# When a chunk's silu is issued: the threshold of three products goes to two

## The chip, the cores and the metric

The kernel runs on one core of a Trainium2 chip. The time is the device time of one execution in microseconds. The engines are TensorE (PE), VectorE (DVE), ScalarE (ACT), GpSimd (POOL) and SyncE (SP); each works through its own list of instructions in order and waits on semaphores for the others.

## The reference

Input x is 2 x 1024 x 128 (two sequences). A feed-forward block with half weight, a recurrence of two layers, and the feed-forward block again:

```
def step(h, uv_t):                                   # the recurrence, 1024 steps, two layers
    gate = sigmoid(u_t)
    cand = tanh(v_t + h @ W_h.T + b_h)
    h_new = gate * cand + (1 - gate) * h
    return h_new, h_new @ W_out.T + b_out

def _ffn(x, gw, uw, dw):                             # one expert, 352 hidden
    return silu(x @ gw.T) * (x @ uw.T) @ dw.T

def ffn(x):                                          # shared expert + 8 experts, top 2 by softmax
    return _ffn(x, shared) + sum(comb[:, e] * _ffn(x, expert[e]) for e in range(8))

x = x + 0.5 * ffn(layernorm(x))                      # half "a"
x = x + recurrent(layernorm(x))                      # two layers
x = x + 0.5 * ffn(layernorm(x))                      # half "b"
```

The recurrence is serial: every one of the 1024 time steps needs the state of the one before, in either layer.

## The kernel before

The work is cut into 16 tiles of 64 time steps (128 tokens). A window is 64 steps long and holds what the engines issue in it. In one step both layers of the recurrence move on, layer 1 by 44 time steps behind layer 0, so there are 1068 steps with recurrence. A step consists of: on PE six small products with 2 columns (L1250, three for each layer, in the last steps one layer alone); on ACT a tanh for each layer (L835, writes feed); on DVE a scan for each layer (L1071, writes hist, the state), and later one addition (L1102, feed) that readies the next step. The next step's small products wait for the scans.

Between these, in program order, the feed-forward block runs. A window of tiles pairs half a of one tile with half b of an earlier one, 256 columns together. Its hidden dimension is worked through in 27 chunks of up to 128 rows (nine experts, three chunks each). One chunk has:

- six passes on PE (L1204, three for gate and three for up, into gu), spread over some steps;
- a silu on ACT (L841), once the six are done;
- two multiplications on DVE (L1022, writes hidden), for half a and for half b;
- a down product on PE for each half (L1228, recorded as two passes each), three chunks behind;
- after each third chunk a gather for each half on DVE (L1041, acc_a and acc_b).

Which step takes what is fixed by a planner in the kernel's own text. deal() spreads the passes over the steps by a room for each step (at most MOST of passes; a down counts 2); within a step a chunk that is already begun has its passes ahead of the downs, and one that begins there has them behind. A pass of chunk j may only stand some steps behind the silu of chunk j - 2 (free(), which reads made[]), since gu has two buffers. plan() gives the silu its step by silu_slot(), puts the multiplication of half a in the second half of that step and that of half b in the first half of the next, and then puts each gather in the half-step where its estimate of DVE's load is lowest (put(), over()). In a half-step DVE's list has scans first (first half only), then gathers, multiplications, and the small work of the norms and the routing; the addition L1102 closes the first half.

Windows whose tiles are in full supply span 64 steps (SPAN, -10 to 54); for the last pairs LAST_SPAN gives 11 to 66, 55 steps. Windows 1 and 2 have half a alone, the last two half b alone.

Of the kernel before, what the change touches and what calls it, by code (L numbers as in the profile page):

```python
# [67 lines left out]

REACH = 7

EARLY = 3
EPS = 1e-5
GUARD = 1e-20
X_SCALE = 16.0
# [99 lines left out]
def macaron(nc, x, ln_g, ln_b, w_in, b_in, b_vh, b_h_row, w_h, w_out, b_out, gate_w, expert_gate,  # L174
# [9 lines left out]
    with ExitStack() as ctx:  # L184
# [199 lines left out]
        def silu_slot(slots):  # L384


            return max(slots) + (0 if slots.count(max(slots)) <= EARLY else 1)

# [921 lines left out]
```

## Time and profile before

| | us |
|---|---|
| median of 3 runs (929.49 to 930.43) | 930.42 |
| the profiled execution | 931.0 |
| its span | 929.2 |
| PE busy | 884.6 |
| DVE busy | 785.3 |
| ACT busy | 537.5 |

The busy times say which engine has most to do, not which one a step waits for. For that the timelines of PE, DVE and ACT are laid beside each other over one step: the time between two groups of small products (L1250) is the length of the step, and what stands directly ahead of the later group, a full list on PE or a late scan on DVE, is what set it.

### The profile page before, as it was taken

What the parts mean: (1) busy time and instruction counts of PE and PEld (TensorE: products, weight loads), DVE (VectorE), ACT (ScalarE), POOL (GpSimd) and SP (SyncE); (2) the same over time, 40 slices, a digit from 0 to 9 for tenths busy, and PEclk for the clock granted to TensorE, in tenths of its full rate; (3) what the DMA queues carried; (4) which work ended last, traced back from release to release, by engine and by line L of the source; (5) the groups of instructions that cost most, each with busy time, mean ns of one, the idle gap of its engine ahead of it and who ended that gap; (6) DMA issues with size and microseconds to landing.
All of it is one profiled execution on the core that took longest, in us unless ns stands there. A gap on an engine that the chain in (4) does not pass through costs nothing.

```text
span 929.2 us, 35091 instructions
## 1 busy us (share of the span) xinstructions
PE 884.6 (95%) x11640; PEld 736.7 (79%) x11640; DVE 785.3 (85%) x4962; ACT 537.5 (58%) x2919; POOL 242.5 (26%) x630
## 2 busy tenths in 40 slices
PE   5789999999999999999999999999999999799998
PEld 4667888888888787888888887878888888688787
DVE  4677888899998999899999999999989998788655
ACT  5334656566666666575656666665756565555433
POOL 4222124132322232231423232322323131210201
PEclk9889999999999999999999999999999999689899
DMA  8100000000000000000000000000000000000000
GB/s 229 32 4 2 6 2 4 4 3 2 9 2 8 3 7 3 2 9 2 9 2 9 2 9 3 8 2 5 6 3 8 3 6 2 5 2 3 7 2 7
DMA packets 12580, 10.13 MB, mean 11 GB/s; under 512 B 2064, under 2 KB 11632, under 8 KB 12400
## 3 DMA queue, kind: packets, MB, share of 16 engines
q1 hardware_dynamic: 12400, 7.89, 3.1%
q8 instruction: 93, 1.52, 0.7%
q14 instruction: 87, 0.71, 0.3%
HBM read 6.84 MB, written 1.05 MB: 8 GB/s over the span
## 4 chain that ended last, share of the span: by engine, by line
PE 83%; DVE 8%; issue 4%; ACT 2%; POOL 1%; DMA 0%; DVEq 0%; SPq 0%; ACTq 0%
PE gu L1204 33%; PE dn L1228 23%; PE zb L1250 22%; DVE hist L1071 5%; ACT feed L835 2%; PE zb L1130 1%; PE zb L1151 1%; DVE feed L1102 1%; PE zb L1133 1%; PE zb L1124 1%; DVE hidden L1022 1%; PE zb L1166 0%; DVE y L944 0%; PE zb L1161 0%; POOL rt_exps_a L682 0%
## 5 line engine op out<-in xcount | busy, mean ns | idle before, releaser
L835 ACT ACTIVATE feed<-zb 128x4 f32<-128x4 f32 x2048 | 286.3, 177 | 317.8 <-PE zb L1250 294.3
L1204 PE MATMUL gu<-xs,w_hi 128*128 128x256 f16 (+3 forms) x2052 | 422.2, 272 | 5.8 <-DVE w_lo L1013 4.0
L1071 DVE TENSOR_TENSOR_SCAN hist<-coef,feed 128x24 f16<-128x24 f32 x2048 | 321.1, 195 | 70.5 <-ACT feed L835 36.7
L1250 PEld LDWEIGHTS zb<-hist,wh_hi 128*128 128x128 f16 x4096 | 257.0, 96 | 145.0 <-DVE hist L1071 91.1
L1250 PE MATMUL zb<-hist,wh_hi 128*128 128x2 f16 x4096 | 342.8, 170 | 22.8 <-DVE hist L1071 18.8
L1228 PE MATMUL dn<-wd,hidden 128*128 128x128 f32 x1890 | 353.3, 288 | 0.2
L1204 PE MATMUL gu<-xs,w_lo 128*128 128x256 f16 (+3 forms) x1026 | 275.9, 271 | 0.0
L1250 PE MATMUL zb<-hist,wh_lo 128*128 128x2 f16 x2048 | 273.7, 164 | 0.0
L1228 PEld LDWEIGHTS dn<-wd,hidden 128*128 128x128 f32 x1890 | 269.9, 192 | 3.3 <-DVE hidden L1022 0.6
L1022 DVE SCALAR_TENSOR_TENSOR hidden<-gu,silu 128x128 f32<-128x128 f32 (+1 forms) x864 | 238.1, 276 | 20.6 <-ACT silu L841 15.0
L1102 DVE TENSOR_TENSOR feed<-hist 128x16 f32<-128x16 f16 (+1 forms) x1067 | 187.7, 176 | 30.4 <-DVE hist L1071 4.1
L1204 PEld LDWEIGHTS gu<-xs,w_hi 128*128 128x128 f16 (+1 forms) x2052 | 195.1, 107 | 13.9 <-issue 4.1
L841 ACT ACTIVATE silu<-gu 128x256 f32<-128x256 f32 (+1 forms) x513 | 178.0, 347 | 48.6 <-PE gu L1204 44.2
L1250 PEld LDWEIGHTS zb<-hist,wh_lo 128*128 128x128 f16 x2048 | 200.5, 100 | 1.1
L1204 PEld LDWEIGHTS gu<-xs,w_lo 128*128 128x128 f16 (+1 forms) x1026 | 109.6, 107 | 3.5
L679 POOL TENSOR_SCALAR rt_shifted_a<-rt_logits_a,rt_top_a 128x8 f32<-128x8 f32 x16 | 5.2, 325 | 192.5 <-DVE rt_top_a L992 192.5
L1041 DVE SCALAR_TENSOR_TENSOR acc_a<-dn,comb_a,acc_a 128x128 f32<-128x128 f32 x128 | 42.9, 335 | 1.2 <-PE dn L1228 0.6
L912 DVE RECIPROCAL coef<-coef 128x32 f32<-128x32 f32 x128 | 42.9, 335 | 0.0
L659 POOL TENSOR_SCALAR ve_y<-mv_y 64x1 f32<-64x1 f32 (+1 forms) x32 | 8.0, 250 | 128.2 <-DVE mv_y L958 128.2
L1041 DVE SCALAR_TENSOR_TENSOR acc_b<-dn,comb_b,acc_b 128x128 f32<-128x128 f32 x120 | 40.6, 338 | 0.7 <-issue 0.4
L679 POOL TENSOR_SCALAR rt_shifted_b<-rt_logits_b,rt_top_b 128x8 f32<-128x8 f32 x16 | 5.1, 321 | 89.9 <-DVE rt_top_b L992 89.9
L798 ACT ACTIVATE coef<-u_tanh 128x128 f32<-128x128 f32 x64 | 27.4, 428 | 1.1
(130 smaller groups left out, 663.5 us busy)
## 6 DMA issues: line engine op xcount, KB each, us to landing
w<-expert_gate SPq DMA_DIRECT2D x3, 352.0 KB, 6.2
w<-expert_up SPq DMA_DIRECT2D x3, 352.0 KB, 7.1
x<-x SPq DMA_DIRECT2D x32, 32.0 KB, 2.1
wd<-expert_down SPq DMA_DIRECT2D x4, 256.0 KB, 6.4
out<-acc_b SPq DMA_DIRECT2D x32, 32.0 KB, 1.8
wd<-expert_down SPq DMA_DIRECT2D x2, 192.0 KB, 7.4
w<-expert_gate SPq DMA_DIRECT2D x2, 176.0 KB, 6.8
w<-expert_up SPq DMA_DIRECT2D x2, 176.0 KB, 6.4
```

What stands on the lines that cost most here:

```text
L679: pool.tensor_scalar(r["shifted"][:], r["logits"][:], r["top"][:, 0:1], None, ALU.subtract).then_inc(stg.sem["pool"], 1)
L798: act.activation(coef[l][q][:, some, GATE::GATE_STEP], u_tanh[l][:, some].unsqueeze(2).to_broadcast([P, TOK // 2, 2]), ACT.Copy, scale=GAT ...
L835: act.activation(c_slots, z.unsqueeze(2).to_broadcast([P, SEQS, 2]), ACT.Tanh, scale=1.0 / Z_SCALE).then_inc(c_ready[l], 1)
L841: act.activation(silu[win.parity(w + j)][0:n, c], gu[win.parity(w + j)][0:n, 0, c], ACT.Silu, scale=UNSCALE).then_inc(silu_ready, 1)
L912: dve.reciprocal(coef[l][q][:, some, INVERSE], coef[l][q][:, some, GATE]).then_inc(stg.sem["dve"], 1)
L1022: dve.scalar_tensor_tensor(out=hidden[j % BEHIND][0:n, c], in0=gu[win.parity(w + j)][0:n, 1, c], scalar=UNSCALE, in1=silu[win.parity(w + j ...
L1041: dve.scalar_tensor_tensor(out=acc[:], in0=dn[win.parity(w + e)][:, cols[h]], scalar=weight, in1=so_far[:], op0=ALU.mult, op1=ALU.add).the ...
L1071: dve.tensor_tensor_scan(out=hist[:, place(g, l):place(g, l) + STATE], data0=at_step(coef[l][d % 2], t), data1=feed[g % 2][:, l].rearrange ...
L1102: dve.tensor_tensor(h_slots, states(g, on, HI), states(g, on, LO), ALU.add)\
L1204: mm = pe.matmul(dst, part[g][:, r], src[:, low, c], start=(g == 0 and p == 0), stop=(p == last), skip_group_check=True)
L1228: mm = pe.matmul(dn[win.parity(w + e)][:, cols[h]], hidden[j % BEHIND][0:n, cols[h]], wd[0:n, j, :], start=(ch == 0 and h == first), stop= ...
L1250: mm = pe.matmul(z, wh16[w][:, l, :], hist[:, place(g - 1, l) + slot:place(g - 1, l) + STATE:SLOTS], start=False, stop=(n == 2), skip_grou ...
```

## The change

silu_slot() returned the step of the last pass if at most three of a chunk's passes fell in that step, and the next step otherwise. Now at most two may.

```diff
--- before.py
+++ after.py
@@ -68,7 +68,7 @@
 
 REACH = 7
 
-EARLY = 3
+EARLY = 2
 EPS = 1e-5
 GUARD = 1e-20
 X_SCALE = 16.0
```

The function that reads it, with its caller in deal():

```python
def silu_slot(slots):
    return max(slots) + (0 if slots.count(max(slots)) <= EARLY else 1)
...
    made[n * JOBS + unit[0]] = silu_slot([dealt.get((unit[0], u), slot) for u in range(4, 10)])
```

Of 513 silus 143 move to the next step, six in a full window, 15 in each of the last three. Their multiplications follow by a step each, and gathers are dealt anew. Because free() looks at made[], some passes of later chunks move by a step too.

DVE in step 19 of a full window (x is the residual saved for later, L934). Before:

```order
L1071 SCALAR_TENSOR_TENSOR hist<-coef,feed 128x24 x2
L1102 TENSOR_TENSOR feed<-hist 128x16
L1022 SCALAR_TENSOR_TENSOR hidden<-gu,silu 96x128
L1071 SCALAR_TENSOR_TENSOR hist<-coef,feed 128x24 x2
L1022 SCALAR_TENSOR_TENSOR hidden<-gu,silu 96x128
L1102 TENSOR_TENSOR feed<-hist 128x16
L934 TENSOR_TENSOR x_1<-acc_a,bo 128x128
L1071 SCALAR_TENSOR_TENSOR hist<-coef,feed 128x24 x2
```

and now:

```order
L1102 TENSOR_TENSOR feed<-hist 128x16
L1022 SCALAR_TENSOR_TENSOR hidden<-gu,silu 96x128
L934 TENSOR_TENSOR x_1<-acc_a,bo 128x128
L1071 SCALAR_TENSOR_TENSOR hist<-coef,feed 128x24 x2
L1022 SCALAR_TENSOR_TENSOR hidden<-gu,silu 96x128
L1102 TENSOR_TENSOR feed<-hist 128x16
L1041 SCALAR_TENSOR_TENSOR acc_b<-dn,comb_b,acc_b 128x128
L1071 SCALAR_TENSOR_TENSOR hist<-coef,feed 128x24 x2
```

The multiplication that stood ahead of the addition feed now stands behind it, ahead of x, and the scans come after both; one step earlier the same chunk has moved out.

PE in step 32 of a full window (zb<-wo is the read-out of the recurrence). Before:

```order
L1250 MATMUL zb<-hist,wh_hi 128x2
L1204 MATMUL gu<-xs,w_hi 128x256
L1228 MATMUL dn<-wd,hidden 128x128
L1151 MATMUL zb<-wo_hi,hist 64x128
L1151 MATMUL zb<-wo_lo,hist 64x128
L1151 MATMUL zb<-wo_hi,hist 64x128
```

and now:

```order
L1250 MATMUL zb<-hist,wh_hi 128x2
L1228 MATMUL dn<-wd,hidden 128x128
L1204 MATMUL gu<-xs,w_hi 128x256
L1151 MATMUL zb<-wo_hi,hist 64x128
L1151 MATMUL zb<-wo_lo,hist 64x128
L1151 MATMUL zb<-wo_hi,hist 64x128
```

The pass that stood first is now that of a chunk which begins here, and stands behind the down product.

PE in steps 980 and 981, in the window of the last full pair. Before, from within step 979's list on to step 981's end:

```order
L1228 MATMUL dn<-wd,hidden 128x128 x2
L1204 MATMUL gu<-xs,w_hi 96x256
L1250 MATMUL zb<-hist,wh_hi 128x2
L1250 MATMUL zb<-hist,wh_lo 128x2
L1250 MATMUL zb<-hist,wh_hi 128x2 x2
L1250 MATMUL zb<-hist,wh_lo 128x2
L1250 MATMUL zb<-hist,wh_hi 128x2
L1204 MATMUL gu<-xs,w_hi 96x256
L1204 MATMUL gu<-xs,w_lo 96x256
L1204 MATMUL gu<-xs,w_hi 96x256 x2
L1204 MATMUL gu<-xs,w_lo 96x256
```

and now, from the small products of step 980 (the row that counts two joins the last small product of one step and the first of the next) to within step 981:

```order
L1250 MATMUL zb<-hist,wh_hi 128x2 x2
L1250 MATMUL zb<-hist,wh_lo 128x2
L1250 MATMUL zb<-hist,wh_hi 128x2 x2
L1250 MATMUL zb<-hist,wh_lo 128x2
L1250 MATMUL zb<-hist,wh_hi 128x2
L1228 MATMUL dn<-wd,hidden 128x128 x2
L1204 MATMUL gu<-xs,w_hi 128x256 x2
L1204 MATMUL gu<-xs,w_lo 128x256
L1204 MATMUL gu<-xs,w_hi 128x256 x2
L1204 MATMUL gu<-xs,w_lo 128x256
L1204 MATMUL gu<-xs,w_hi 96x256
```

One step has no passes at all now, and the next one has both downs and all six passes of a chunk, with one of the following chunk where that fits the planner's account.

## Rows read from the trace of the kernel before

**Rows 1.** Page, part 4: the chain that ended last, by engine.
```profile
PE 83%; DVE 8%; issue 4%; ACT 2%; POOL 1%; DMA 0%; DVEq 0%; SPq 0%; ACTq 0%
```

**Rows 2.** Timeline, PE: start us, duration us, engine, line, operation, tiles, count.
```profile
377.88 0.18 PE L1250 MATMUL zb<-hist,wh_hi 128*128 128x2 f16 x1
...
378.40 0.39 PE L1228 MATMUL dn<-wd,hidden 96*128 96x128 f32 x2
378.62 0.18 PE L1250 MATMUL zb<-hist,wh_hi 128*128 128x2 f16 x1
...
378.81 0.47 PE L1228 MATMUL dn<-wd,hidden 96*128 96x128 f32 x2
379.12 0.38 PE L1204 MATMUL gu<-xs,w_hi 128*96 128x256 f16 x2
...
379.48 0.18 PE L1250 MATMUL zb<-hist,wh_hi 128*128 128x2 f16 x1
...
380.22 0.18 PE L1250 MATMUL zb<-hist,wh_hi 128*128 128x2 f16 x1
...
380.83 0.32 PE L1151 MATMUL zb<-wo_hi,hist 128*64 128x128 f16 x1
...
381.32 0.18 PE L1250 MATMUL zb<-hist,wh_hi 128*128 128x2 f16 x1
```

**Rows 3.** Timeline, DVE, the same steps.
```profile
378.77 0.18 DVE L1102 TENSOR_TENSOR feed<-hist 128x16 f32<-128x16 f16 x1
379.02 0.29 DVE L1022 SCALAR_TENSOR_TENSOR hidden<-gu,silu 128x128 f32<-128x128 f32 x1
379.22 0.30 DVE L1071 TENSOR_TENSOR_SCAN hist<-coef,feed 128x24 f16<-128x24 f32 x2
...
379.62 0.18 DVE L1102 TENSOR_TENSOR feed<-hist 128x16 f32<-128x16 f16 x1
379.72 0.35 DVE L912 RECIPROCAL coef<-coef 128x32 f32<-128x32 f32 x1
379.98 0.28 DVE L1071 TENSOR_TENSOR_SCAN hist<-coef,feed 128x24 f16<-128x24 f32 x2
```

**Rows 4.** Timeline, ACT, the silu of step 29.
```profile
378.60 0.38 ACT L841 ACTIVATE silu<-gu 128x256 f32<-128x256 f32 x1 [0.17 <-PE gu L1204]
```

**Rows 5.** Timeline, DVE, a gather in the second half of step 13.
```profile
366.58 0.35 DVE L1041 SCALAR_TENSOR_TENSOR acc_a<-dn,comb_a,acc_a 128x128 f32<-128x128 f32 x1
366.85 0.29 DVE L1071 TENSOR_TENSOR_SCAN hist<-coef,feed 128x24 f16<-128x24 f32 x2
```

**Rows 6.** Timeline, DVE, a multiplication ahead of x, near the end.
```profile
831.27 0.18 DVE L1102 TENSOR_TENSOR feed<-hist 128x16 f32<-128x16 f16 x1
831.39 0.29 DVE L1022 SCALAR_TENSOR_TENSOR hidden<-gu,silu 128x128 f32<-128x128 f32 x1
831.60 0.28 DVE L934 TENSOR_TENSOR x<-acc_a,bo 128x128 f32<-128x128 f32 x1
831.79 0.30 DVE L1071 TENSOR_TENSOR_SCAN hist<-coef,feed 128x24 f16<-128x24 f32 x2
```

**Rows 7.** Timeline, DVE, st_y behind a multiplication, near the end.
```profile
842.51 0.31 DVE L1071 TENSOR_TENSOR_SCAN hist<-coef,feed 128x24 f16<-128x24 f32 x2
...
843.22 0.17 DVE L958 BATCH_NORM_AGGREGATE mv_y<-st_y 64x2 f32<-64x6 f32 x1
843.37 0.31 DVE L1071 TENSOR_TENSOR_SCAN hist<-coef,feed 128x24 f16<-128x24 f32 x2
```

**Rows 8.** Timeline, PE, both ends of the 23 steps (980 to 1002).
```profile
831.22 0.17 PE L1250 MATMUL zb<-hist,wh_hi 128*128 128x2 f16 x1
...
850.15 0.17 PE L1250 MATMUL zb<-hist,wh_hi 128*128 128x2 f16 x1
```

**Rows 9.** Windows: stretch, its length, busy us of each engine (instructions), clock, DMA.
```profile
800.00:812.00 12.00, 8.64 (x108) 6.31 (x109) 8.23 (x54) 6.03 (x37) 4.00 (x10) 0.50 0.03 8
832.00:851.00 19.00, 19.00 (x264) 16.60 (x263) 17.04 (x107) 10.82 (x62) 1.06 (x3) 1.00 0.01 3
```

## The prediction

> **What bounds the kernel now.** I read the chain of waits first. 83% of it lies on PE and 8% on DVE [rows 1]. That looks like a plain TensorE bound, but the timelines say something narrower. The recurrence is a ring: PE's six small products (L1250), two tanh on ACT, two scans on DVE (L1071), and PE again. From one group of small products to the next the ring needs 0.74 us (377.88 to 378.62) [rows 2]. The feed-forward products fill PE's gaps, and PE's own list for a step is nearly as long as the ring. The six small products take 0.19 (378.62 to 378.81), and each further pass takes 0.11, since three passes fill 379.12 to 379.48 less a small start. Five passes behind them make 0.74 when gate and up passes (L1204) come first, and that is the step at 377.88. So a step lasts as long as the longest of three things: the ring, PE's list, and what DVE must finish before its next scan. Whatever is taken from one that is not the longest is worth nothing. I number the 64 steps of a window from 0; the rows [rows 2 to 4] are steps 29 to 32 of one window, and the other full windows repeat them within 0.01 us.
>
> **Late silus, the part that speaks for the change.** In step 29 the silu starts at 378.60, when the products of its own step are done [rows 4]. DVE has issued its feed at 378.77, would take the next instruction 0.09 to 0.10 later (as behind the feed at 379.62), and gets the multiplication only at 379.02. The scan behind it starts at 379.22 where the ring wanted about 379.10 [rows 3]. The same pattern stands in six steps of a full window (16, 18, 29, 31, 38, 46), 0.63 us of late scans in all. The change takes all six away. But what follows decides how much comes back. Behind step 29 PE's interval is 0.86 (378.62 to 379.48) [rows 2]. Its list there starts with a down product: 0.31 for the first down (378.81 to 379.12), where a down behind passes takes 0.22 (378.40 to 378.62), then three passes. It is 0.83 long by itself. So only 0.02 comes back. Behind steps 16 and 38 PE's own list is as long as the interval, and behind 31 stands the read-out, a step of 1.10 (380.22 to 381.32): nothing comes back from these three. Behind 18 it is 0.03, and behind 46 the full 0.10, since that list is short. Six late silus give 0.15 us a window, not 0.63.
>
> **Gathers that leave the second half-steps.** The planner puts the gathers (L1041) where it sees room, and the first halves that the multiplications leave take some. A gather in a second half holds DVE for 0.27 (366.58 to 366.85) [rows 5] against the 0.21 of a multiplication (831.39 to 831.60) [rows 6]. Steps 13, 15, 22, 24 and 42 lose theirs, and the following intervals fall to 0.74, by 0.04, 0.01, 0.04, 0.03 and 0.04, so 0.17. New ones in steps 18, 20, 31 and 48 lie in front of long PE lists and cost nothing.
>
> **What the moved multiplications run into.** In the new place the first multiplication shares a second half with other DVE work in three steps, and once the second one shares a first half.
> - Step 19 gets a multiplication ahead of x (L934). The trace has that very row of instructions once, near its end: feed at 831.27, scan at 831.79, so 0.52 [rows 6] against 0.33 in an ordinary step. The scan comes 0.17 to 0.19 late. PE's list in step 19 grows to 0.83 and gives 0.09 of cover. Net of the two, 0.11 late for step 20.
> - Step 30 gets one ahead of the reciprocal, which alone holds DVE for 0.26 (379.72 to 379.98) [rows 3]. With 0.21 more in front, feed to scan becomes 0.09 + 0.21 + 0.26 = 0.56. PE's list of 0.83 in step 30 hides part, which leaves 0.11.
> - Step 47 gets one ahead of mv_fb. Its kin mv_y holds the scan for 0.15 (843.22 to 843.37) [rows 7], so 0.40 + 0.09 + 0.21 + 0.15 = 0.85 against 0.74: 0.10 after rounding down.
> - Step 33 gets the second multiplication ahead of st_y, then feed and mv_y. This also stands in the trace already: scan at 842.51, next at 843.37, 0.86 for a step of 0.74 [rows 7]. I take 0.11.
>
> From below these four are worth nothing if DVE catches up behind the scan. From above they are worth the whole 0.19 + 0.22 + 0.11 + 0.12. I take the values with PE's cover, 0.42 in all, since three of the four follow from rows of just these instructions.
>
> **What PE's order runs into.** The planner lets a chunk start only some steps after the silu of the chunk two before. In three places its first pass moves one step on, and with that from ahead of the downs to behind them, as the order shows. A list that begins with a down costs about 0.09 more: the first down then takes 0.31 instead of 0.22 [rows 2]. In step 32, where PE is the longest already (1.10), that is +0.08. In step 49 five passes now start with a down, 0.83 against 0.74: +0.09. In step 19 it is the cover used above.
>
> The Trainium skill (TensorE: Matmul & The Clock Gate, LDWEIGHTS) has the time of a weight load depend on its columns alone; by that the place of a down in the list would not matter, and 0.17 us a window, some 2 us over the program, would not be lost. The two rows, 0.31 and 0.22 for equal downs [rows 2], disagree with it, and I go by them.
>
> A full window: -0.15 - 0.17 + 0.42 + 0.17 = +0.27 us. It applies in twelve windows: +3.2. Two early windows carry only half a pair and have shorter PE lists, so less cover: about +0.33 each, +0.65 together. Before the recurrence runs there are no steps to be late, and I take 0.
>
> **The window of the last full pair.** There the planner works without slack (a span of 55 steps instead of 64), 15 silus move, and the chunk after each waits for them. Every other step (980, 984 and so on, counting all steps) loses all gate and up passes, and the step behind it gets a whole chunk: 10, 11, 12, 11, 12 and 8 passes, downs included. An emptied step still lasts the ring's 0.74; a filled one lasts 0.19 + 0.09 + 0.11 a pass, so 1.38, 1.49, 1.60, 1.49, 1.60 and 1.16, together 8.7. Of the other seventeen steps eleven are ring-long (8.1), and six keep a longer PE list or a read-out (5.0). Sum 21.8. Before, these 23 steps run from 831.22 to 850.15, 18.9 us [rows 8], and PE is busy 19.00 of 19.00 us at a granted clock of 1.00 [rows 9]. So +2.9; a few waits that go at the window's ends give 0.3 back: +2.6. Bounds: 0 if PE's queued passes could fill the emptied steps (they can't, since the ring's next group stands in front of them), and 7.0 more if the clock halves (below).
>
> Behind it comes the last, half-wide window with 128-column passes: emptied and filled steps again, but six short passes nearly fit, +0.3. In the tail without recurrence a down follows its chunk's products at less distance. Silu 0.38 [rows 4] plus multiplication 0.29 [rows 3] is about what lies between, so up to 0.1 at each of seven places: between 0 and 0.7, I take 0.3.
>
> **Sum.** 3.2 + 0.65 + 2.6 + 0.6 = +7.05 us. Against the profiled execution of 931.0 us (span 929.2) that is 938.1. The median of the timed runs lies 0.6 below that execution, so 937.5 us.
>
> **The rivals.**
> *The waits come back in full.* If PE's lists shrank with the ring, 0.63 for the silus and 0.26 for the gathers would count in each of twelve windows: -10.7, and with the last pair's +2.6 and the 0.6 between execution and median 922.3. For it speaks that each late scan is real and sits on the ring. Against it are the intervals that PE's list already fills [rows 2].
> *It evens out.* The four DVE meetings and the later first passes are absorbed: a full window gives 0.27 - 0.42 - 0.17 = -0.32, twelve of them -3.9, and with +2.6 and +0.6 the time is 929.7 (930.4 with the early windows' +0.65). Against it stands that one of the meetings is in the trace with its late scan [rows 7].
> *The clock falls in the last pair.* Emptied steps leave PE idle between bursts. The trace has a stretch of this kind: at 800 to 812 us, where no feed-forward products stand, PE is busy 8.64 of 12 us and the granted clock is 0.50, the lower level of 1.2 GHz [rows 9]. With it each of the 64 passes in filled steps costs 0.11 more: +7.0, so 944.5. It decides from the point at which the pair's busy share falls as low as there; the filled steps last twice as long as the emptied ones, which speaks against it. The Trainium skill (TensorE: Matmul & The Clock Gate, HAM oscillation) warns of exactly such bursts with gaps; whether these gaps are enough no row here shows.
> *Nothing moves.* Excluded: the order shows 143 silus a step later.
>
> **How the numbers follow.** Forecast 0.66; full return 0.07; evens out 0.11; clock 0.10; something dearer in between 0.06. A measurement of this kernel tells about 0.2% (1.9 us) from no change. Slower holds the forecast, the clock and the dearer case: 0.81, less a little of the forecast's lower edge. Same holds the even case and that edge, 0.11, and faster the rest, 0.08. The range goes from 931.5, where the DVE meetings cost next to nothing but the last pair's burst stays, to 944.
>
> **What would show it.** Right: the steps behind 29 at 0.83 and not 0.74; scans behind 19, 30, 33 and 47 late with a multiplication ahead of them; in the last pair's window PE intervals of 0.74 and 1.4 to 1.6 in turn, and 2.9 us more between the same steps. Wrong: a full window shorter than before, or a granted clock under 1.00 between 831 and 855 us.

## The result, and the profile after

The change makes the kernel slower: 941.18 us in the median (940.3 to 942.21), against 930.42, a ratio of 1.0118 [1.0101, 1.0136]. The forecast was 937.5 with a range to 944.0. The profiled execution of after took 940.3 us, with a span of 938.5. One execution of the kernel of experiment 2 took 2234.77 us, for a reason that stays open, and its ratio leaves that one out.

The page of after, in the same parts as the table and rows 1 before: busy times, the granted clock in 40 slices, and the chain by engine.

```profile
PE 884.4 (94%) x11640; PEld 738.5 (79%) x11640; DVE 782.6 (83%) x4962; ACT 530.7 (57%) x2919; POOL 243.0 (26%) x630
...
PEclk9899999999999999999999999999999999599999
...
PE 79%; DVE 11%; issue 5%; ACT 4%; POOL 1%; DMA 0%; DVEq 0%; SPq 0%; ACTq 0%
```

PE is busy as long as before (884.4 and 884.6). So all 9.3 us of the longer span are time in which PE has nothing to do, and the chain has moved from PE (83% in [rows 1]) to DVE, ACT and issue. The clock isn't the cause: the one low slice is the stretch without feed-forward products, which is low before as well (0.50 at 800 to 812 us in [rows 9]), and the mean granted clock is 0.976 before and 0.977 after.

The span comes apart by the starts of the small products (L1250) of each step (windows counted from 0 by the recurrence; the tail is what follows the last of them):

| part of the program | before to after, us | forecast |
|---|---|---|
| up to the first step | -1.2 | 0 |
| windows 0 to 2 | +0.4 | +0.65 |
| windows 3 to 14 (full) | +2.3 | +3.2 |
| window 15 (the last full pair) | +3.1 | +2.6 |
| window 16 (half-wide) | +3.0 | +0.3 |
| tail without recurrence | +1.7 | +0.3 |
| sum | +9.3 | +7.05 |

The stretch up to the first step took 45.4 to 46.3 us in the profiled executions of five kernels whose order there is that of before (before itself 46.3), and 45.0 to 46.0 in four with that of after (after itself 45.0), so most of its -1.2 says nothing of the change. In the second line window 0 gives -0.5 and windows 1 and 2, which the forecast meant, +0.8; window 0 differs from before by -0.6 to +0.4 in the other kernels too.

**A full window.** The timeline of PE in after, steps 30 to 32, which [rows 2] show before:

```profile
378.51 0.18 PE L1250 MATMUL zb<-hist,wh_hi 128*128 128x2 f16 x1
...
378.71 0.47 PE L1228 MATMUL dn<-wd,hidden 96*128 96x128 f32 x2
379.01 0.38 PE L1204 MATMUL gu<-xs,w_hi 128*96 128x256 f16 x2
...
379.34 0.17 PE L1250 MATMUL zb<-hist,wh_hi 128*128 128x2 f16 x1
...
380.20 0.18 PE L1250 MATMUL zb<-hist,wh_hi 128*128 128x2 f16 x1 [0.20 <-DVE hist L1071]
...
380.41 0.46 PE L1228 MATMUL dn<-wd,hidden 128*128 128x128 f32 x2
...
381.39 0.18 PE L1250 MATMUL zb<-hist,wh_hi 128*128 128x2 f16 x1
```

and of DVE there:

```profile
378.72 0.17 DVE L1102 TENSOR_TENSOR feed<-hist 128x16 f32<-128x16 f16 x1
378.99 0.31 DVE L1071 TENSOR_TENSOR_SCAN hist<-coef,feed 128x24 f16<-128x24 f32 x2
...
379.46 0.17 DVE L1102 TENSOR_TENSOR feed<-hist 128x16 f32<-128x16 f16 x1
379.54 0.28 DVE L1022 SCALAR_TENSOR_TENSOR hidden<-gu,silu 128x128 f32<-128x128 f32 x1
379.74 0.34 DVE L912 RECIPROCAL coef<-coef 128x32 f32<-128x32 f32 x1
380.00 0.24 DVE L1071 TENSOR_TENSOR_SCAN hist<-coef,feed 128x24 f16<-128x24 f32 x2
```

Three readings. Between the feed at 378.72 and the scan at 378.99 DVE has no other work, where the late multiplication of [rows 3] stood; but the interval goes only from 0.86 to 0.83 (378.51 to 379.34), and no idle time stands at 379.34: PE's list, down first, fills it. The step behind has the multiplication ahead of the reciprocal, the scan at 380.00 is 0.54 behind feed, and PE waits 0.20 for it: 0.86 where 0.74 was. And the read-out step, with its down now first, takes 1.19 (380.20 to 381.39) where it took 1.10.

**The last full pair.** PE in after at step 984 (emptied) and 985 (filled), counting all steps:

```profile
836.10 0.17 PE L1250 MATMUL zb<-hist,wh_hi 128*128 128x2 f16 x1
...
836.83 0.18 PE L1250 MATMUL zb<-hist,wh_hi 128*128 128x2 f16 x1 [0.41 <-DVE hist L1071]
...
837.03 0.69 PE L1228 MATMUL dn<-wd,hidden 96*128 96x128 f32 x4
...
838.21 0.27 PE L1204 MATMUL gu<-xs,w_hi 128*96 128x256 f16 x1
838.32 0.17 PE L1250 MATMUL zb<-hist,wh_hi 128*128 128x2 f16 x1
```

The emptied step lasts the ring, 0.73, with 0.41 of it idle; the filled one lasts its list, 1.49. The windows view of the same stretch as [rows 9]:

```profile
832.00:851.00 19.00, 16.93 (x226) 15.10 (x224) 13.86 (x91) 8.43 (x51) 1.03 (x3) 1.00 0.01 3
```

PE was busy for 19.00 of 19.00 us, now for 16.93, and the clock is still 1.00. The 23 steps of [rows 8] take 22.10 us for 18.93 (832.41 to 854.51 by the same starts).

**The half-wide window.** PE in after at step 1045:

```profile
888.26 0.18 PE L1250 MATMUL zb<-hist,wh_hi 128*128 128x2 f16 x1 [0.51 <-DVE hist L1071]
...
888.35 0.69 PE L1228 MATMUL dn<-wd,hidden 128*128 128x128 f32 x4
888.88 0.38 PE L1204 MATMUL gu<-xs,w_hi 128*96 128x256 f16 x2
...
889.53 0.17 PE L1250 MATMUL zb<-hist,wh_hi 128*128 128x2 f16 x1
```

Its passes have 256 columns, and there are four down passes. So this window has the pattern of the one before, and six filled steps (five of 1.27 to 1.49, one of 1.05) where the forecast took six short passes that nearly fit.

**The tail.** PE, ACT and DVE in after, by start:

```profile
923.78 0.61 ACT L841 ACTIVATE silu<-gu 96x128 f32<-96x128 f32 x2 [0.64 <-PE gu L1204]
...
923.91 1.00 PE L1228 MATMUL dn<-wd,hidden 128*128 128x128 f32 x4
924.08 0.63 DVE L1022 SCALAR_TENSOR_TENSOR hidden<-gu,silu 96x128 f32<-96x128 f32 x2 [0.62 <-ACT silu L841]
...
924.75 0.28 PE L1204 MATMUL gu<-xs,w_hi 128*128 128x128 f16 x2
```

Two chunks now go together: twelve passes, two silus in a row (x2), two multiplications in a row, and the downs of both in a block that waits for them, from 923.91 to the next pass at 924.75. In before one chunk's downs follow one chunk's passes and the other chunk's silu is hidden. Two chunks took 1.23 there and take 1.51 here, about 0.3 at each of five places, which makes 1.5 of the +1.7.

### The profile page after: what moved, and what is told of

Read it like the earlier page. It is cut to its first block, busy times and chain, and to the rows that moved or that the text cites. A ratio compares the mean times of both kernels' runs of the same rounds, so it can differ in the third digit from the quotient of the medians.

```text
span 938.5 us, 35091 instructions
## 1 busy us (share of the span) xinstructions
PE 884.4 (94%) x11640; PEld 738.5 (79%) x11640; DVE 782.6 (83%) x4962; ACT 530.7 (57%) x2919; POOL 243.0 (26%) x630
## 3 DMA queue, kind: packets, MB, share of 16 engines
q8 instruction: 93, 1.52, 0.7%
HBM read 6.84 MB, written 1.05 MB: 8 GB/s over the span
## 4 chain that ended last, share of the span: by engine, by line
PE 79%; DVE 11%; issue 5%; ACT 4%; POOL 1%; DMA 0%; DVEq 0%; SPq 0%; ACTq 0%
PE gu L1204 30%; PE dn L1228 22%; PE zb L1250 21%; DVE hist L1071 6%; ACT feed L835 2%; DVE feed L1102 1%; PE zb L1130 1%; PE zb L1151 1%; DVE hidden L1022 1%; PE zb L1133 1%; PE zb L1124 1%; ACT silu L841 1%; DVE coef L912 1%; PE zb L1166 1%; PE zb L1161 0%
## 5 line engine op out<-in xcount | busy, mean ns | idle before, releaser
L1204 PE MATMUL gu<-xs,w_hi 128*128 128x256 f16 (+3 forms) x2052 | 420.8, 271 | 6.1 <-DVE w_lo L1013 4.0
L1071 DVE TENSOR_TENSOR_SCAN hist<-coef,feed 128x24 f16<-128x24 f32 x2048 | 321.6, 195 | 87.2 <-ACT feed L835 46.7
L1250 PEld LDWEIGHTS zb<-hist,wh_hi 128*128 128x128 f16 x4096 | 258.7, 96 | 149.5 <-DVE hist L1071 100.5
L1250 PE MATMUL zb<-hist,wh_hi 128*128 128x2 f16 x4096 | 342.0, 170 | 31.8 <-DVE hist L1071 26.8
L1204 PE MATMUL gu<-xs,w_lo 128*128 128x256 f16 (+3 forms) x1026 | 274.5, 270 | 0.0
L1250 PE MATMUL zb<-hist,wh_lo 128*128 128x2 f16 x2048 | 273.3, 164 | 0.0
L1204 PEld LDWEIGHTS gu<-xs,w_hi 128*128 128x128 f16 (+1 forms) x2052 | 195.0, 107 | 14.6 <-issue 4.1
L1250 PEld LDWEIGHTS zb<-hist,wh_lo 128*128 128x128 f16 x2048 | 199.6, 100 | 1.0
L1204 PEld LDWEIGHTS gu<-xs,w_lo 128*128 128x128 f16 (+1 forms) x1026 | 109.0, 106 | 3.4
```

The source lines that it names most:

```text
L1071: dve.tensor_tensor_scan(out=hist[:, place(g, l):place(g, l) + STATE], data0=at_step(coef[l][d % 2], t), data1=feed[g % 2][:, l].rearrange ...
L1204: mm = pe.matmul(dst, part[g][:, r], src[:, low, c], start=(g == 0 and p == 0), stop=(p == last), skip_group_check=True)
L1250: mm = pe.matmul(z, wh16[w][:, l, :], hist[:, place(g - 1, l) + slot:place(g - 1, l) + STATE:SLOTS], start=False, stop=(n == 2), skip_grou ...
```

## The experiments

"Theory A" in the expectations is the one of the prediction: a step lasts as long as the longest of the ring, PE's list and DVE's work before the next scan, so a late silu in front of a full list is worth nothing, while a DVE meeting without cover and a first pass that moves behind a down cost their full price. Medians are in us, ratios are to the kernel before on the same chip. In some variants line numbers are one lower (L1249 is L1250, L1203 is L1204, and so on).

**1. All windows but the last ones, and the last ones alone.** silu_slot() gets its threshold as an argument, in both calls:

```diff
-        def silu_slot(slots):
-            return max(slots) + (0 if slots.count(max(slots)) <= EARLY else 1)
+        def silu_slot(slots, most=EARLY):
+            return max(slots) + (0 if slots.count(max(slots)) <= most else 1)
...
+    2 if n < 15 else 3      # the first kernel
+    3 if n < 15 else 2      # the second
```

> The threshold of two holds for the deals of windows up to 14, three from 15 on; so the late windows and the tail are as before. Theory A (the cost of the change is steps that empty and fill in the last windows, and a smaller one in the full windows): 2.5 us from the full windows and what the beginning gives back, so 931.5 to 933.5 us; steps 19 to 49 of a full window read as in the changed kernel (step 32 at 1.19, step 34 at 0.86, step 49 at 0.83). Theory B (the full windows carry most of the 10.8 us and the last ones only pass it on): 937 or more.

> The threshold of two holds only for the deals from window 15 on. Theory A: the last full pair, the half-wide window and the tail lose 3.1, 3.0 and 1.7 us as in the changed kernel, so 938.2 us, with PE intervals of 0.74 and 1.4 to 1.6 in turn. Theory B: 933 or less.

Measured: 933.74, 1.0031 [1.0018, 1.0044]; and 938.73, 1.0086 [1.0064, 1.0108]. The two add up to 1.0117, where the change itself has 1.0118. In the first kernel the full windows are step for step those of after, and windows 15 and 16 and the tail those of before (within 0.03 us). In the second windows 1 to 14 are within 0.02 us of before; window 15 is +3.20, window 16 +2.98, the tail +1.70. So a good quarter of the loss lies in windows 0 to 14, and the rest in the last three stretches.

**2. The last deal alone** (`2 if n == 17 else 3`).

> The threshold of two holds for the deal of the very last window alone, which runs in the tail without recurrence. Theory A (there a down comes too soon behind its chunk's products and waits for silu and multiplication, 0.3 us at each of five places): the tail grows by 1.5 to 1.7 us, everything ahead of it as before, 931.6 to 932.2 us. Theory B (the tail's 1.7 us in the changed kernel is work pushed over from the window before): 930.4 or less.

Measured: 931.58, 1.0024 [1.0011, 1.0036]; the tail is 30.18 for 28.58, +1.60. The tail's price belongs to its own deal. The same trace has a warning: window 15 holds the same instructions as before and is 1.24 us shorter. The windows view, first of before, then of this kernel, over the same stretch:

```profile
815.00:835.00 20.00, 19.93 (x255) 17.40 (x252) 16.77 (x111) 11.73 (x62) 3.32 (x11) 0.88 0.01 2
```

```profile
815.00:835.00 20.00, 19.93 (x271) 17.47 (x270) 17.70 (x117) 12.39 (x66) 3.33 (x11) 0.98 0.01 2
```

The granted clock rises back from 0.50 behind the stretch without feed-forward products at slightly different times, and in single executions that moves window 15 by about 1 us. What a profile shows in window 15 is therefore read from steps 980 on, where the clock is 1.00, or not below 1 us.

**3. The silus, multiplications and gathers of the change, but the passes dealt as before.** made[], which free() reads, keeps 3:

```diff
-                        made[...] = silu_slot([...])
+                        made[...] = silu_slot([...], 3)
...
-                    at = silu_slot([slots[j, 4 + p] for p in range(6)])
+                    at = silu_slot([slots[j, 4 + p] for p in range(6)], 2)
```

> Silus, multiplications and gathers stand as in the changed kernel, but the passes are dealt as before (what deal() notes for the silu uses three). Theory A: no step is emptied or filled, no first pass moves behind the downs; what is left is the late silus and gathers gained and the DVE meetings paid, about +0.15 a full window and little in the last ones: 931 to 934 us. Theory C (the later silus themselves slow the last windows, by waits of the passes and downs on hidden): 937 or more.

Measured: 945.8, 1.0168 [1.0151, 1.0185], far slower than expected. That is the time of theory C, but the loss isn't where theory C has it, in the last windows: it stands in the full ones. A full window is 1.38 us longer than before. Three steps carry it: 18 (0.73 to 1.21), 31 (0.74 to 1.34) and 48 (0.74 to 1.23). The timelines of PE and of DVE at step 18:

```profile
373.62 0.17 PE L1249 MATMUL zb<-hist,wh_hi 128*128 128x2 f16 x1
...
374.01 0.27 PE L1203 MATMUL gu<-xs,w_lo 128*96 128x256 f16 x1
374.72 0.27 PE L1203 MATMUL gu<-xs,w_hi 128*128 128x256 f16 x1 [0.43 <-DVE hidden L1021]
374.83 0.17 PE L1249 MATMUL zb<-hist,wh_hi 128*128 128x2 f16 x1
```

```profile
374.31 0.27 DVE L1021 SCALAR_TENSOR_TENSOR hidden<-gu,silu 128x128 f32<-128x128 f32 x1
```

A pass at the end of PE's list needs the gu buffer that the multiplication of the chunk two before still reads (374.31 to 374.58). The small products at 374.83 stand behind it. So theory A missed a fourth thing that a step can wait for: a buffer that DVE frees. The free() rule, whose later first passes were two of the prediction's costs, is what buys that wait off: 0.17 us a window against 1.57 (0.48 + 0.60 + 0.49). On the other steps the theory held: 34 at +0.12 and 20 at +0.15 for the DVE meetings. In windows 15 and 16 this kernel has no filled steps, and its tail is 28.69: filling and emptying comes from free() alone, not from the silus.

**4. The price of a down in front.** The kernel before with all passes of a step ahead of its downs:

```diff
-                        if begun:
-                            gate_or_up(win, on, w, j, branch, passes)
+                        gate_or_up(win, on, w, j, branch, passes)
...
-                    for j, w, on, branch, passes, begun in products_at(win, k):
-                        if not begun:
-                            gate_or_up(win, on, w, j, branch, passes)
```

> The kernel before with every gate and up pass of a step ahead of its downs, also that of a chunk that begins there. Theory A (a list that begins with a down product is 0.09 longer): steps 21, 37 and 56 of a full window fall from 0.83 to 0.74 and 45 by 0.08, 17 and 30 hardly, since a late silu's scan stands there too; about 0.35 a window, 924 to 926 us. Rival (the place of a down does not matter, a weight load's time hangs on its columns alone): 930.4, each step as before.

Measured: 932.26, 1.0023 [1.0014, 1.0033]. The steps whose list began with a down get shorter, by 0.06 to 0.07 where 0.08 to 0.09 was foreseen: 21 goes from 0.831 to 0.758, 37 from 0.828 to 0.764, 45 from 0.869 to 0.805, 56 from 0.829 to 0.757. PE in this kernel at step 21:

```profile
370.83 0.18 PE L1250 MATMUL zb<-hist,wh_hi 128*128 128x2 f16 x1
...
371.04 0.27 PE L1204 MATMUL gu<-xs,w_hi 128*128 128x256 f16 x1
371.15 0.61 PE L1228 MATMUL dn<-wd,hidden 128*128 128x128 f32 x4
371.59 0.17 PE L1250 MATMUL zb<-hist,wh_hi 128*128 128x2 f16 x1
```

But the total was missed: a full window gains 0.16 instead of 0.35, since step 39 gets longer by 0.08 and others by 0.01 to 0.02; the program gains 2.5 us in windows 0 to 14 and loses in window 16 (+0.7) and in the tail (31.29 for 28.58), where the downs now come later (that they hold up what waits for them is my reading, not shown). The stretch up to the first step took 46.7 to 47.4 us in the three kernels that have the passes first there (this one and the last two of experiment 8) and 44.8 to 46.3 in the eleven others; with one profiled execution of each, a price of that order there is likely but not shown. The weight loads of downs and passes (PEld) in before, each shape by itself:

```profile
L1228 PEld LDWEIGHTS dn<-wd,hidden 128*128 128x128 f32 x1260 | 180.7, 192 | 1.9
...
L1204 PEld LDWEIGHTS gu<-xs,w_hi 128*128 128x128 f16 x1368 | 123.7, 98 | 11.9 <-issue 4.1 <-DVE hidden L1022 1.7
...
L1204 PEld LDWEIGHTS gu<-xs,w_hi 128*96 128x96 f16 x684 | 71.4, 125 | 2.0 <-DVE hidden L1022 1.6
```

A down's weight load takes 0.19 and a pass's 0.10, both of 128 columns, and a pass's load of 96 columns takes 0.13. A cause that fits is that a pass covers most of the load behind it and a product of 2 columns doesn't; the trace shows the durations, and the runs the effect of the order. The Trainium skill (TensorE: Matmul & The Clock Gate, LDWEIGHTS) has the time of a load go by its columns alone; these rows disagree, and they decide. The four steps speak of something else, the place of the load in the list: the prediction drew from that section that the place doesn't matter, but a duration that goes by columns says nothing of what covers it.

**5. One multiplication ahead of x, and two late silus in front of full lists.** The first kernel moves chunk 17's silu alone, with the old deal (`2 if n < 15 and j == 17 else 3`); the second moves chunks 16 and 26 (`2 if n < 15 and j in (16, 26) else 3`, in made[] as well), whose late scans stand in steps 16 and 38.

> One silu of each window moves alone (chunk 17, in full windows from step 18 to 19, windows up to 14), passes dealt as before. Its first multiplication then stands ahead of x in step 19. Theory A: the interval of step 19 falls from 0.86 to 0.74 (late silu gone, no list that begins with a down), that of step 20 rises from 0.74 to about 0.88 (feed to scan 0.49 to 0.52 instead of 0.33, with no cover from a long list), step 23 falls 0.04: about 0.3 us in all, 930.0. If the meeting on DVE cost nothing, step 20 stays at 0.74 and the whole is 1.9 us faster, 928.4.

> Only two silus of each window move, those of chunks 16 and 26 (steps 16 and 38 of a full window), whose late scans stand ahead of steps in which PE's own list is as long; four gathers move to first halves with them. Theory A (a late scan ahead of a full list costs nothing, so its removal gives nothing): steps 17 and 39 stay at 0.82 and 0.81 us; only the gathers' 0.12 a window comes back, about 928.6 us. Theory C (each late scan comes back in full): steps 17 and 39 fall by 0.08 and 0.05 too, another 1.5 us, 927.

Measured: 928.74, 0.9996 [0.9986, 1.0005]; and 929.43, 0.9998 [0.9988, 1.0007]. Neither ratio tells a change; the steps do. In the first kernel step 19 goes from 0.862 to 0.744, since its late silu is gone and its list is short without the moved first pass, and step 20 from 0.742 to 0.891. DVE there:

```profile
371.79 0.18 DVE L1102 TENSOR_TENSOR feed<-hist 128x16 f32<-128x16 f16 x1
371.88 0.28 DVE L1022 SCALAR_TENSOR_TENSOR hidden<-gu,silu 96x128 f32<-96x128 f32 x1
372.08 0.28 DVE L934 TENSOR_TENSOR x<-acc_a,bo 128x128 f32<-128x128 f32 x1
372.28 0.29 DVE L1071 TENSOR_TENSOR_SCAN hist<-coef,feed 128x24 f16<-128x24 f32 x2
```

Feed to scan is 0.49, the price of the meeting 0.15. In after the same meeting costs 0.10, since PE's longer list in step 19 gives cover. In the second kernel step 17, behind the silu of step 16, stays at 0.825 and step 39 at 0.806. PE at step 17:

```profile
366.76 0.18 PE L1250 MATMUL zb<-hist,wh_hi 128*128 128x2 f16 x1
...
366.95 0.47 PE L1228 MATMUL dn<-wd,hidden 96*128 96x128 f32 x2
...
367.58 0.17 PE L1250 MATMUL zb<-hist,wh_hi 128*128 128x2 f16 x1
```

No wait stands in it before or behind: a late silu in front of a full list returns nothing. What this kernel gains in a window (0.10) comes from gathers that were dealt anew, steps 14, 16 and 19.

**6. Gathers to the first half on a tie.** The kernel before, with put()'s choice of place:

```diff
-                slot, half = min(places, key=lambda place: over(*place, ns) - over(place[0]))
+                slot, half = min(places, key=lambda place: (over(*place, ns) - over(place[0]), place[1]))
```

> The kernel before (threshold three), with the gathers dealt so that among places of equal estimate the first half of a step is taken. In a full window the gathers of steps 13, 15, 22, 24 and 42 go to first halves, silus and passes stay. Theory A (a gather in a second half makes the next scan late by about 0.05 us, one in a first half by nothing): steps 14, 16, 23, 25 and 43 fall by 0.05, 0.02, 0.04, 0.04 and 0.04 as in the changed kernel, 0.17 to 0.19 a window, so 927.5 to 928.8 us. Theory B (their gain in the changed kernel came from the silus that left, not from their place): 930.0 to 930.4.

Measured: 927.06, 0.997 [0.9959, 0.9981]: faster than both kernels. DVE in the step of [rows 5]:

```profile
364.85 0.18 DVE L1102 TENSOR_TENSOR feed<-hist 128x16 f32<-128x16 f16 x1
365.18 0.31 DVE L1071 TENSOR_TENSOR_SCAN hist<-coef,feed 128x24 f16<-128x24 f32 x2
```

Feed to scan is 0.33, the ordinary distance, where the gather made it 0.38 (366.47 to 366.85). Steps 14, 16, 19, 23 and 25 lose 0.03 to 0.05 each; step 18 gets 0.05, and a window gains 0.13. So the part of the change that speaks for it can be had alone. Twelve such windows make 1.6 to 1.8 us of the 3.2 between the medians; window 15 from step 980 on and window 16 give 0.2 to 0.3 each, and for the rest the profile has only the stretches that vary between executions.

**7. The half-wide window with narrow passes.** The change, with wide() cut by one, which also leaves two down passes in a step (half b alone) where there were four:

```diff
-            return 0 <= n <= TILES
+            return 0 <= n < TILES
```

> The changed kernel (threshold two), with the last half-wide window's passes 128 columns wide instead of 256 and its down products for half b alone. Theory A (that window lost 3.0 us because its filled steps hold passes of 256 columns at 0.11 us each): its filled steps 1045, 1049, 1053, 1057 and 1061 fall from 1.3 to 1.5 us to at most 0.9, so 2.5 us or more come back in that window and up to 1.5 more in the chunks of it that lie in the tail, 936 to 938 us. Theory D (the filled steps are long for another cause, such as waits for hidden): they stay over 1.2 us. If the clock falls with the lighter load, the small products and passes grow there instead.

Measured: 941.58, 1.0129 [1.011, 1.0148], no gain. The windows view over 885 to 905 us, after and then this kernel:

```profile
885.00:905.00 20.00, 17.10 (x185) 14.44 (x183) 10.03 (x60) 5.93 (x34) 0.00 (x0) 1.00 0.01 2
```

```profile
885.00:905.00 20.00, 17.09 (x153) 14.50 (x151) 9.62 (x58) 5.87 (x33) 0.00 (x0) 0.50 0.01 2
```

The narrow passes should have made the filled steps short. They stay at 1.31 to 1.52, because the granted clock in this stretch is 0.50, the lower level of 1.2 GHz, where after has 1.00: the steps with 128 columns at the lower level last what those with 256 last at the upper. Its four executions have a mean clock of 0.956 to 0.958, those of after 0.977 and 0.978. So the run doesn't tell what narrow passes alone would do. In favour of theory A stand rows of after: no idle time stands inside a filled step, and six passes of 128 columns take 0.34 us in its tail at 1.00 (923.24 to 923.58), where six of 256 take 0.65 (888.88 to 889.53). The clock falls in both kernels, at 866 us; in after it is back at 872, in this kernel at 914, and window 16 gets 2.2 us longer than there. What makes it fall no run here shows. The Trainium skill (TensorE: Matmul & The Clock Gate, HAM oscillation) warns that bursts of products with gaps between them lose the clock; in this pair the same steps are emptied and filled, and they ran at the upper level with wide passes and at the lower with narrow ones.

**8. Can the parts be put together?** The kernel of experiment 6 with the silus of the last windows a step later and the old deal; with the passes ahead of the downs in windows under 15; with both.

> Gathers prefer first halves; the threshold of two only in the deals from window 15 on, and only for silus and multiplications, the passes dealt as before. Theory A: the late scans of the last full pair's window go (0.4 to 0.5 us) without emptied steps, on top of the 3.2 us of the gathers: 926 to 927 us. Theory C (later silus stall passes there as they did in full windows): 928 or more.

> Gathers prefer first halves, and up to window 14 every gate and up pass of a step stands ahead of its downs; from window 15 on and in the tail the order is as before. Theory A: the 2.6 us that passes first gave in windows 0 to 14 come without the 3.4 us that it cost in the half-wide window and the tail: 924 to 925.5 us. Rival (the first passes then wait for hidden as often as a down's weight load is hidden): 927 or more.

> The two before it together. Theory A: their gains lie in different windows and add: 923.5 to 925 us.

Measured: 927.43, 0.9973 [0.9962, 0.9984]; 927.2, 0.9977 [0.9968, 0.9987]; 927.32, 0.9979 [0.9969, 0.9988]. None differs measurably from experiment 6. In the second, steps 21, 37, 45 and 56 get shorter by 0.06 to 0.07 each than in experiment 6, but 25, 39 and 57 longer by 0.04, 0.07 and 0.02, which leaves 0.12 a window, 1.5 us in the windows up to 14. In the profiled executions window 16 takes 0.65 of that and the stretch up to the first step 1.4 (see experiment 4); that these are what the medians lose too is not shown. The lowest median of the study is that of the tie rule alone.

## Why the prediction was right, and where it wasn't

The direction held, and so did the mechanism in the full windows and the last full pair; in the half-wide window and on mv_fb a step was wrong, the tail was under-sized, and one thing wasn't seen. That the time still lies in the range is in part luck: the half-wide window and the tail were missed by 4.1 us together (the tail went past its own bound of 0.7), and smaller misses the other way with the room up to 944, for which the prediction names no term, took that up.

*Late silus.* Right. Step 30 went from 0.853 to 0.827 (forecast 0.83), steps 17 and 39 stayed at 0.825 and 0.806, step 47 gave back 0.10. Experiment 5 shows the zero by itself.

*Gathers.* Steps 14, 16, 23 and 25 gave 0.05, 0.03, 0.04 and 0.04. Step 43 was to give 0.04 and gave 0.01: its scan is late for another reason, a reciprocal that stands ahead of feed and a small routing operation (rt_ipair) beside it.

*Meetings on DVE.* Steps 20, 31 and 34 came out at +0.10, +0.12 and +0.12, against 0.11 each (the four terms of the prediction add up to 0.43, not 0.42). Step 48, behind the meeting with mv_fb, gave +0.015 where 0.10 was forecast. The step that failed is the one that took mv_fb's 0.15 from mv_y in [rows 7]: mv_y there still waits for the statistics ahead of it. In after the pair reads

```profile
393.47 0.17 DVE L982 BATCH_NORM_AGGREGATE mv_fb<-st_fb 128x2 f32<-128x6 f32 x1
393.55 0.27 DVE L1071 TENSOR_TENSOR_SCAN hist<-coef,feed 128x24 f16<-128x24 f32 x2
```

and holds the scan for 0.08 to 0.09.

*A down in front.* Steps 32 and 49 got +0.09 each, against 0.08 and 0.09, and experiment 4 takes 0.06 to 0.07 away by undoing it elsewhere. The sum of a full window by the medians of its steps is +0.205, against +0.27; mv_fb is more than that difference, and the gather of step 43 takes a part back.

*The last full pair.* The filled steps took 1.38, 1.49, 1.59, 1.49, 1.60 and 1.35, against 1.38, 1.49, 1.60, 1.49, 1.60 and 1.16. The last also holds the products of the recurrence's inputs (L1133, L1138), which I had left out of its list. The emptied steps are every fourth one, not every other, as the prediction has it; its six filled steps count them rightly. The 23 steps came out at +3.2 for +2.9, window 15 at +3.1 for +2.6; the 0.3 that the window's ends were to give back is not seen. The clock stayed at 1.00, so that rival is out, with PE busy for 16.93 of 19.00 us.

*The half-wide window.* This step failed: "with 128-column passes" was taken from the window having one half left, but wide() makes every window up to the last tile 256 columns wide, and the passes are padded. +0.3 was forecast, +3.0 came. The working for the last full pair, applied to this window's six filled steps, would have given it: they are 3.5 longer than the same steps before, and the rest of the window gives back 0.5.

*The tail.* This term was under-sized: 0.1 at each of seven places was forecast with bounds of 0 and 0.7; it is about 0.3 at five places, and 1.6 to 1.7 in all (experiments 1 and 2). The forecast saw one chunk's silu and multiplication coming closer to its own downs; what happened is that chunks went in pairs, so that two silus and two multiplications stand in a row between passes and downs.

*Not seen.* Why free() delays the first passes. I took this only as a cost; experiment 3 shows that without it the change would be slower still, by the wait for a gu buffer.

The span's error of 2.2 us (9.3 for 7.05) is the half-wide window's 2.7 and the tail's 1.4 and window 15's 0.5, less 1.1 for windows 0 to 14 and 1.2 for the start. The remaining 1.5 of the 3.7 us between forecast and median is how the profiled executions stand to their medians: 0.6 above for before, 0.9 below for after.

## What to carry to other kernels

In a software pipeline around a serial loop a late instruction is worth what the longest of the other lists leaves over in its own step, so the gain of removing it is read from the next step's interval and not from its lateness. A rule that ties one stage to a later one (here, first passes to silus two chunks back) spreads a half-step's delay in the steady state thinly, but where the schedule has no slack it bunches the work, and the bunches set the time; count those stretches first. And the widths of operands in the last stages are to be read from the trace and not from what the stage has to compute.

## What the runs showed of the hardware that I had not expected

- With the same pattern of filled and emptied steps the granted clock differed with the width of the passes: with 256 columns it was back at 1.00 seven us after a fall, with 128 columns (and the downs of one half alone) it stayed at 0.50 for 48 us (experiment 7). The equal busy times there, 17.10 and 17.09 of 20 us, are not equal work, since a pass of 128 columns takes 0.11 us at the lower level and 0.06 at the upper. The gaps of 0.41 to 0.51 us in every fourth step did not cost after the clock (1.00 in 832 to 851 and 885 to 905 us).
- Executions of the same instructions differ by 3 to 4 us: those of before beside experiment 1 lie between 928.0 and 932.0, its first kernel's between 931.2 and 934.1. The mean granted clock goes with it: the 23 of before beside experiment 2 took 928.1 to 929.0 us at 0.978 and 930.3 to 931.4 at 0.976. In the profiled executions of kernels that are alike there, the stretch up to the first step differs by 0.9 us and window 15 by 1.2. What sets it in an execution stays open.
- A float32 weight load of 128 columns takes 0.19 us, a float16 one 0.10, and a float16 one of 96 columns 0.13; a step that has the float32 load right behind a product of 2 columns is 0.06 to 0.07 longer (experiment 4).
